# A 17-tap convolution by products at seven points, with plain float32 neighbour products

### What is the reference?

```python
h = relu(bn1(conv1d(xc, conv1_w, 0)))             # 1 tap, 128 -> 128 features
h = bn2(conv1d(h, conv2_w, 8))                    # 17 taps along the rows
x_conv = relu(h + xc)
s = x @ w_se.T + b_se                             # 3 columns
A = exp(-dist(s, s)) * adj
x_nmp = A @ relu(x @ w_msg.T + b_msg)
# GRU gates r, z, n from x_conv, x_nmp and x, then
x = layernorm(x + gru)                            # first layer
aggregated = adj @ x                              # second layer
h = (1 + eps) * x + aggregated
x = layernorm(x + relu(h @ W1 + b1) @ W2 + b2)
```

### What was edited?

A quad of four batches is convolved together, four outputs at a time. The transformed rows are evaluated at plus and minus 1, 2 and one half and at infinity; each point is a short convolution of five weight blocks (four at infinity) over 4 x 64 columns, and the point results are recombined on VectorE, with one copy on ScalarE for each pair of points. The tap combinations are made once at the start. The stationary and the moving operand of the neighbour product and the aggregate stay in plain float32, without splits; the last copy of the adjacency goes half to ScalarE. All loops are unrolled; x is loaded, transposed and put through the first convolution three pairs ahead, and the messages two pairs ahead. The statistics of both layer norms of an iteration are joined in one group of small operations. The start-up vectors are loaded as rows and transposed. The diff, cut:

```diff
-    PAD = TAPS // 4
-    MP = M + 2 * PAD
-    EVEN, ODD = (TAPS + 1) // 2, TAPS // 2
+    PAD = TAPS // 2
+    J = N // 4
+    JP = J + 5
+    HP = 4 * JP
+    VN = 4 * JP
+    HLEN = 4 * HP + 8
+    GLEN = 4 * HP + 4
+    HALF = 4 * J
+    AHEAD = 3
+    RING, NAT_RING, T_RING = 4, 3, 5
+    assert D == P and M == P and HID == 2 * P and TAPS == 17 and PAIRS % 2 == 0 and PAIRS >= 6
+    ALPHAS = (1.0, 2.0, 0.5)
+    LAMBDAS = tuple(1.0 / (2 * a * (a * a - b) * (a * a - c))
+            for a, b, c in ((1.0, 4.0, 0.25), (2.0, 1.0, 0.25), (0.5, 1.0, 4.0)))
+    INF = 6
+    FIRST = {minus(0): 0, plus(0): 4, minus(1): 12, plus(1): 16, minus(2): 20, plus(2): 24, INF: 28}
+POINT_BANK = {minus(0): CV, plus(0): GNI, minus(1): GNH, plus(1): CV, minus(2): GNI, plus(2): CV, INF: GNH}
...
@@ gpsimd
-    def adjT_second(n):
-        pool.wait_ge(adjT_hi_ready, n)
-        pool.tensor_tensor(adjT_lo[:], adjT[:], adjT_hi[:].bitcast(F32), ALU.subtract)\
-            .then_inc(adjT_lo_ready, 1)
+    taps = conv2_nat[:, :, 0:16].rearrange("o i (g b) -> o i g b", b=4)
+    pool.wait_ge(conv2_loaded, 16)
+    pool.tensor_tensor(pool_even, taps[:, :, :, 0], taps[:, :, :, 2], ALU.add).then_inc(pool_taps, 1)
+    pool.tensor_tensor(pool_odd, taps[:, :, :, 1], taps[:, :, :, 3], ALU.add).then_inc(pool_taps, 1)
+    pool.wait_ge(pool_taps, 2)
+    pool.tensor_tensor(u_nat[minus(0)], pool_even, pool_odd, ALU.subtract).then_inc(unit_ready, 1)
+    pool.wait_ge(bn_var, 1)
...
@@ scalar
-    def adjT_first(n):
-        act.wait_ge(adjT_ready, n)
-        act.activation(adjT_hi[:], adjT[:], ACT.Copy).then_inc(adjT_hi_ready, 1)
+    def v_first(q, g):
+        vs = slice(2 * g, min(2 * g + 2, 7))
+        act.wait_ge(v_ready, 4 * q + g + 1)
+        if q >= 1:
+            if g < 3:
+                act.wait_ge(plus_done, 3 * (q - 1) + g + 1)
+            else:
+                act.wait_ge(inf_done, q)
+        act.activation(v_hi[:, vs, :], v_t[:, vs, :], ACT.Copy).then_inc(v_hi_ready, 1)
+    def copy_minus(q, a):
+        act.wait_ge(minus_done, 3 * q + a + 1)
+        if 3 * q + a >= 1:
+            act.wait_ge(pm_ready, 3 * q + a)
+        act.activation(m_minus[:], ps[:, POINT_BANK[minus(a)], 0:HALF], ACT.Copy, scale=ALPHAS[a])\
+            .then_inc(minus_copied, 1)
+    def gate_hidden(i):
+        act.wait_ge(xgate_done, i + 1)
+        act.activation(ghn[:], ps[:, GNH, :], ACT.Identity, bias=cols[:, BHH + GATE_N:BHH + GATE_N + 1])\
+            .then_inc(ghn_ready, 1)
...
@@ vector
-    def x1_second(n, piece=WHOLE):
-        ts = tiles_of(piece)
-        dve.wait_ge(x1_hi_ready, n)
-        dve.tensor_tensor(x1_lo[:, ts], x1[:, ts], x1_hi[:, ts].bitcast(F32), ALU.subtract)\
-            .then_inc(x1_lo_ready, 1)
-    def split_u1(i):
-        dve.wait_ge(h1_ready, i + 2)
-        dve.tensor_copy(hs_hi[:, 0], hs[:, 1]).then_inc(u1_hi_ready, 1)
-        dve.wait_ge(u1_hi_ready, i + 2)
-        dve.tensor_tensor(hs_lo[:, 0], hs[:, 1], hs_hi[:, 0].bitcast(F32), ALU.subtract)\
-            .then_inc(u1_ready, 1)
-            dve.tensor_tensor(hs[:, 2], hs[:, 0], hs[:, 1], ALU.subtract)
-            dve.tensor_tensor(hs[:, 3, :, 0:MP - 1], hs[:, 0, :, 1:MP], hs[:, 1, :, 0:MP - 1],
-                              ALU.subtract).then_inc(diffs_ready, 1)
-            dve.tensor_tensor(amask_lo[:], amask[:], amask_hi[:].bitcast(F32), ALU.subtract)\
-                .then_inc(amask_ready, 1)
+    def weights_at(a):
+        alpha = ALPHAS[a]
+        taps = conv2_nat[:, :, 0:16].rearrange("o i (g b) -> o i g b", b=4)
+        dve.scalar_tensor_tensor(tap_even, taps[:, :, :, 2], alpha ** 2, taps[:, :, :, 0],
+                                 ALU.mult, ALU.add)
+        dve.scalar_tensor_tensor(tap_odd, taps[:, :, :, 3], alpha ** 2, taps[:, :, :, 1],
+                                 ALU.mult, ALU.add).then_inc(tap_terms, 1)
+        dve.wait_ge(tap_terms, a)
+        dve.scalar_tensor_tensor(u_nat[minus(a)], tap_odd, -alpha, tap_even,
+                                 ALU.mult, ALU.add).then_inc(u_ready, 1)
+        dve.scalar_tensor_tensor(u_nat[plus(a)], tap_odd, alpha, tap_even,
+                                 ALU.mult, ALU.add).then_inc(u_ready, 1)
+    def padded(tile, at, n=2):
+        return tile[:, at:at + 4 * VN].rearrange("c (j s) -> c j s", s=4)[:, :, 0:n]
+    def v_pair(q, a, step):
+        dve.wait_ge(v_step, step)
+        if q >= 1:
+            dve.wait_ge(v_split, 4 * (q - 1) + a + 1)
+        dve.scalar_tensor_tensor(v_t[:, plus(a), :], ev[:, :, 0], ALPHAS[a], ev[:, :, 1],
+                                 ALU.mult, ALU.add)
+        dve.scalar_tensor_tensor(v_t[:, minus(a), :], ev[:, :, 0], -ALPHAS[a], ev[:, :, 1],
+                                 ALU.mult, ALU.add).then_inc(v_ready, 1)
+    def v_unit_first(q):
+        dve.wait_ge(h1_ready, 2 * q + 2)
+        dve.tensor_tensor(g1[:], hs[:, 2:2 + GLEN], hs[:, 0:GLEN], ALU.subtract).then_inc(v_step, 1)
+        dve.scalar_tensor_tensor(ev[:], padded(hs, 2), -4.25, padded(hs, 4), ALU.mult, ALU.add)\
+            .then_inc(v_step, 1)
+        dve.wait_ge(v_step, STEPS * q + 2)
+        dve.tensor_tensor(ev[:], ev[:], padded(hs, 0), ALU.add).then_inc(v_step, 1)
+    def v_unit_last(q):
+        v_pair(q, 0, STEPS * q + 3)
+    def v_other(q, a):
+        dve.scalar_tensor_tensor(ev[:], padded(g1, 0), -0.25 if a == 1 else -4.0, padded(g1, 2),
+                                 ALU.mult, ALU.add).then_inc(v_step, 1)
+        v_pair(q, a, STEPS * q + 3 + a)
+    def v_infinite(q):
+        if q >= 1:
+            dve.wait_ge(v_split, 4 * q)
+        at = v_t[:, INF, :].unsqueeze(2)
+        dve.scalar_tensor_tensor(at, padded(g1, 2, 1), -4.25, padded(g1, 4, 1), ALU.mult, ALU.add)\
+            .then_inc(v_step, 1)
+        dve.wait_ge(v_step, STEPS * q + 6)
+        dve.tensor_tensor(at, at, padded(g1, 0, 1), ALU.add).then_inc(v_ready, 1)
+    def v_second(q, g):
+        vs = slice(2 * g, min(2 * g + 2, 7))
+        dve.wait_ge(v_hi_ready, 4 * q + g + 1)
+        dve.tensor_tensor(v_lo[:, vs, :], v_t[:, vs, :], v_hi[:, vs, :].bitcast(F32), ALU.subtract)\
+            .then_inc(v_split, 1)
+    def sums(q, p1):
+        return yc[q % 2][:].rearrange("c k (g j s) -> c (k g) j s", g=2 * BP, s=2)[:, :, :, p1]
+    def conv_out(q, a):
+        n = 3 * q + a + 1
+        alpha = ALPHAS[a]
+        m_plus = ps[:, POINT_BANK[plus(a)], 0:HALF].rearrange("c (b j) -> c b j", b=4)
+        m_min = m_minus[:].rearrange("c (b j) -> c b j", b=4)
+        dve.wait_ge(minus_copied, n)
+        dve.wait_ge(plus_done, n)
+        dve.scalar_tensor_tensor(m_pm[:, :, 0, :], m_min, -1.0 / alpha, m_plus, ALU.mult, ALU.add)
+        dve.scalar_tensor_tensor(m_pm[:, :, 1, :], m_plus, alpha, m_min, ALU.mult, ALU.add)\
+            .then_inc(pm_ready, 1)
+        if a == 0:
+            dve.wait_ge(xs_ready, 2 * q + 2)
+        if n == 1:
+            dve.wait_ge(ls_ready, 1)
+        dve.wait_ge(pm_ready, n)
+        if a > 0:
+            dve.wait_ge(y_added, n - 1)
+        pm = m_pm[:].rearrange("c b s j -> c (b s) j")
+        for p1 in range(2):
+            ins = dve.scalar_tensor_tensor(sums(q, p1), pm, ls[:, p1, a:a + 1], sums(q, p1),
+                                           ALU.mult, ALU.add)
+        ins.then_inc(y_added, 1)
+    def conv_out_infinite(q):
+        dve.wait_ge(inf_done, q + 1)
+        dve.wait_ge(y_added, 3 * q + 3)
+        at = yc[q % 2][:].rearrange("c k (b s j e) -> c (k b) s j e", b=BP, s=2, e=2)[:, :, 1, :, 1]
+        dve.scalar_tensor_tensor(at, ps[:, POINT_BANK[INF], 0:HALF].rearrange("c (b j) -> c b j", b=4),
+                                 bn_scale[:, 1:2], at, ALU.mult, ALU.add).then_inc(conv_added, 1)
+    def mask(i):
+        dve.wait_ge(adj_turned, i + 1)
+        dve.wait_ge(exp_ready, i + 1)
+        dve.tensor_tensor(amask[:], ps[:, DA:DB + 1, :], expd[:], ALU.mult).then_inc(amask_ready, 1)
+    def adj_diagonal(i):
+        if i == 0:
+            dve.wait_ge(eps_ready, 1)
+        dst = adjT[i % 2][:].rearrange("c b (s n) -> c b s n", s=4)[:, :, 0:4:3, :]
+        src = ps[:, DA:DB + 1, :].rearrange("c b (s n) -> c b s n", s=4)[:, :, 0:4:3, :]
+        dve.tensor_tensor(dst, src, diag[:].unsqueeze(1).unsqueeze(1).to_broadcast([P, BP, 2, P]), ALU.add)\
+            .then_inc(adj_diag_ready, 1)
...
@@ tensor
-    def parity_conv(dst, blocks, part, first, end):
-        for a in range(first, end):
-            ins = split_product(dst, blocks[a], hs_hi[:, part, :, a:a + M], hs_lo[:, part, :, a:a + M],
-                                a == 0, a == len(blocks) - 1)
-        return ins
+    def point(q, v):
+        groups = 4 if v == INF else 5
+        hi = v_hi[:, v, :].rearrange("c (b j) -> c b j", b=4)
+        lo = v_lo[:, v, :].rearrange("c (b j) -> c b j", b=4)
+        dst = ps[:, POINT_BANK[v], 0:HALF].rearrange("c (b j) -> c b j", b=4)
+        for g in range(groups):
+            block_ = W16 if g == 4 else FIRST[v] + g
```

(202 more changed lines are left out.)

1327 lines of the change are left out of this document (674 added, 653 removed).

### Where does the old version spend its time?

One profiled execution on the slowest core, in us unless ns is written; L12 is line 12 of the kernel. 1 busy time (PEld: TensorE's weight loads), 2 busy tenths in 40 slices (PEclk: granted clock), 3 DMA queues, 4 the chain that ended last, 5 costly groups with the idle time before them and its releaser, 6 DMA issues.

```text
span 468.9 us, 8240 instructions
## 1 busy us (share of the span) xinstructions
PE 441.0 (94%) x3019; PEld 401.1 (86%) x3019; DVE 354.4 (76%) x796; ACT 255.5 (54%) x447; POOL 195.4 (42%) x364
## 2 busy tenths in 40 slices
PE   3799899999999999999999999999999999999954
PEld 2698889899898989999898999989899998989843
DVE  1678669688786879778686978778797887869674
ACT  2435553746556464655646474664637366564543
POOL 4303525253452625354262436336252634526332
PEclk9899999999999999999999999999999999999997
DMA  6310010301102020200202010020202002010001
GB/s 165 115 46 24 23 47 1 91 0 41 49 0 89 0 89 0 64 26 0 89 0 89 0 67 22 13 76 0 89 0 77 13 26 64 0 67 1 24 0 45
DMA packets 17168, 19.15 MB, mean 41 GB/s; under 512 B 3299, under 2 KB 12902, under 8 KB 17030
## 3 DMA queue, kind: packets, MB, share of 16 engines
q1 hardware_dynamic: 16310, 17.77, 12.0%
q10 hardware_dynamic: 720, 1.12, 0.8%
q0 software_dynamic: 128, 0.13, 0.3%
HBM read 14.82 MB, written 4.19 MB: 41 GB/s over the span
## 4 chain that ended last, share of the span: by engine, by line
PE 59%; DVE 20%; POOL 12%; ACT 4%; DMA 2%; issue 2%; SPq 1%; DVEq 0%; POOLq 0%
PE ps L982 12%; PE ps L983 11%; PE ps L984 11%; DVE hs L867 4%; DVE r L852 4%; PE ps L1140 3%; PE ps L1043 3%; PE ps L1045 3%; PE ps L1044 3%; DVE u L854 3%; POOL lr L435 2%; DVE w L858 2%; PE ps L1128 2%; ACT r_t L627 2%; PE ps L1114 2%; DMA bn<-in_L_gnn_bn_m_dram 2%
## 5 line engine op out<-in xcount | busy, mean ns | idle before, releaser
L982 PE MATMUL ps<-hs_hi,w_hi 128*128 128x256 f32 x416 | 124.6, 300 | 0.9 <-DVE msg_pre L881 0.9
L984 PE MATMUL ps<-hs_hi,w_lo 128*128 128x256 f32 x416 | 117.9, 283 | 0.0
L983 PE MATMUL ps<-hs_lo,w_hi 128*128 128x256 f32 x416 | 117.7, 283 | 0.0
L467 POOL TENSOR_TENSOR adjT_lo<-adjT,adjT_hi 128x1024 fp32r<-128x1024 f32 x16 | 38.7, 2420 | 142.2 <-ACT adjT_hi L550 142.2
L982 PEld LDWEIGHTS ps<-hs_hi,w_hi 128*128 128x128 f32 x416 | 78.8, 190 | 4.8 <-DVE hs_lo L878 1.1
L983 PEld LDWEIGHTS ps<-hs_lo,w_hi 128*128 128x128 f32 x416 | 78.7, 189 | 0.0
L984 PEld LDWEIGHTS ps<-hs_hi,w_lo 128*128 128x128 f32 x416 | 78.6, 189 | 0.0
L486 POOL TENSOR_TENSOR d<-xT,n_t 128x512 f32<-128x512 f32 x15 | 20.4, 1358 | 41.3 <-ACT n_t L638 41.3
L653 ACT ACTIVATE msg_hi<-msg_pre 128x512 fp32r<-128x512 f32 x16 | 10.1, 632 | 46.2 <-DVE msg_pre L881 46.2
L797 DVE TENSOR_TENSOR amask<-ps,expd 128x1024 f32<-128x1024 f32 x16 | 19.6, 1224 | 20.5 <-PE ps L1140 20.5
L852 DVE TENSOR_SCALAR r<-r_t 128x512 f32<-128x512 f32 x16 | 16.5, 1034 | 22.5 <-ACT r_t L627 22.5
(11 more groups left out here) (172 smaller groups left out, 1281.1 us busy)
## 6 DMA issues: line engine op xcount, KB each, us to landing
adj_nat<-in_adj_dram SPq DMA_DIRECT2D x16, 512.0 KB, 3.6
x_nat<-in_x_dram SPq DMA_DIRECT2D x16, 256.0 KB, 2.7
out_dram<-out_nat SPq DMA_DIRECT2D x15, 256.0 KB, 2.2
conv_nat<-in_L_gnn_conv_w_dram ACTq DMA_DIRECT2D x1, 1088.0 KB, 5.7
ih_nat<-in_L_gnn_w_ih_dram SPq DMA_DIRECT2D x1, 384.0 KB, 7.7
gin<-in_L_gnn_W_dram SPq DMA_DIRECT2D x2, 128.0 KB, 6.1
out_dram<-last_out SPq DMA_DIRECT2D x2, 128.0 KB, 1.7
hh_nat<-in_L_gnn_w_hh_dram SPq DMA_DIRECT2D x1, 192.0 KB, 10.2
```

Of the source, the lines that this page charges most:

```text
L467: pool.tensor_tensor(adjT_lo[:], adjT[:], adjT_hi[:].bitcast(F32), ALU.subtract)\
L982: pe.matmul(dst, w_hi[:, block_, :], moving_hi, start=start, stop=False)
L983: pe.matmul(dst, w_hi[:, block_, :], moving_lo, start=False, stop=False)
L984: return pe.matmul(dst, w_lo[:, block_, :], moving_hi, start=False, stop=stop)
```

### What were the times without the change?

| quantity | before |
|---|---|
| median of 3 runs | 468.35 us (468.23 to 469.76) |
| span of the profiled execution | 468.9 us |
| TensorE (PE) busy | 441.0 us, 94% |
| VectorE (DVE) busy | 354.4 us, 76% |
| ScalarE (ACT) busy | 255.5 us, 54% |
| GpSimd (POOL) busy | 195.4 us, 42% |
| moved by DMA | 19.15 MB, mean 41 GB/s |

### Did it help?

The edit cost 9.1% of the run time.

The kernel after takes 511.94 us (median of 4 runs, 511.39 to 512.63) against 469.0 us for the kernel before beside it: 1.091 times as long, 95% interval 1.088 to 1.094. TensorE is busy for less time than before, and yet the span is 41 us longer. The page of the kernel after: span, busy us and share of each engine, and the granted clock in 40 slices.

The account below looks back on a forecast made before the run. TensorE was taken as the limit between start-up and tail: 2.5 us saved a pair, 40 us for sixteen, gave about 428 us; 8 us allowed for stalls and start-up made 436 us, range 424 to 453.

Parts of the forecast that it names:

- The work that TensorE loses: TensorE, each pair: 27 convolution matmuls dropped, 3.2 us; net gain 2.5 us after 0.7 us added by two plain float32 products.
- the dearer plain float32 products: Neighbour product and aggregate on TensorE: 1.8 us each where the three-way split took 1.44; two add 0.7 us a pair.
- the term of 8 us for stalls and start-up together: Allowance of 8 us for points waiting on PSUM banks that VectorE must empty and for weight combinations before the first point.
- VectorE's load: VectorE, each pair: some 22 us before, splits leaving and about 9 us coming, ending near 21 us in a pair of 24.
- The way to a slower kernel that I named: New VectorE operations at 1.39 us instead of 0.43, VectorE at 27 to 28 us a pair, about 485 us; slower: 0.05.

### Why was the prediction wrong?

The forecast was 436 us and faster; the kernel took 511.9 us against 469.0, slower by 9%. The main cause is the order of work on ScalarE: the scaling that makes x1, the first layer's output, stood behind a copy of the adjacency, and that copy waited for VectorE, so that TensorE's product of adjacency and x1 (the aggregate) came late. With that copy alone moved behind the scaling in odd pairs, the kernel took 476.9 us, 35 us less; moved in every pair, 467.5 us, 44 us less and 0.5% faster than the kernel before.

- **The work that TensorE loses was sized rightly.** Nine fewer weight blocks a pair, less the dearer plain float32 products, were put at 2.5 us a pair. At the full clock and without idle time, pairs 1 to 14 went from 26.9 to 24.3 us, 2.6 us; without the two last of them, from which work had moved to the start, the difference is 2.3 us. When the reorders took the waits away, pairs of 24.97 and 23.46 us were what remained, 24.2 on average, against the 24.4 us (26.9 less 2.5) that the sum stands on.
- **The step that failed is the term of 8 us for stalls and start-up together, which kept TensorE nearly full.** In pairs 1 to 14 TensorE idled 35.1 us in place of 2.0, and 12.3 us more went to the half clock that followed; start-up and the first pair took 73.9 us in place of 50.1; the last pair and the tail took 7.2 us more. These 76.3 us, less 35.3 us of work taken out of pairs 1 to 14, are the 41 us that the span grew. The order of ScalarE alone was worth 44 of them. The allowance was taken from how busy VectorE would be, and busy time said nothing here: ScalarE was 52% busy and held TensorE up.
- **Why the wait came where it did.** The point products are spread unevenly: an odd pair has one of them, an even pair two, between the transposes of the norm's input and the aggregate, so in an odd pair TensorE is there sooner. And the diff put the first recombination of point results and the mask on VectorE ahead of the adjacency, the copy of the adjacency on ScalarE behind that, and x1 behind the copy. The norm's shift, the last input of x1, was ready at 247.96 us in one such pair, and the scaling started at 251.44. The diff and the order of its lists showed this; I read the durations and not the order.
- **VectorE's load was sized rightly, and was not the limit.** Near 21 us a pair were forecast; it was busy 18.9 to 19.8 us in the pairs shown. With ScalarE, the start-up and two smaller things reordered and the same work on VectorE, a pair took 24.2 us and TensorE was busy for 48.32 of 48.43 us in two pairs of the middle. The way to a slower kernel that I named, new operations of 270 elements at 1.39 us each, did not come: 276 elements took 0.44 us (0.66 in two operations of a quad) and 1108 took 1.31. The kernel became slower for another reason than the one I priced.
- **The clock was left out.** The prediction had no term for it. After waits of 3 us TensorE's granted clock fell to half in six of the seven odd pairs from 1 to 13; in the seventh it stayed full after a wait as long, and that pair took 27.5 us where the others took 28.1 to 30.3. With the wait filled by twenty useless matmuls the clock stayed full and the kernel took 500.1 us, 12 us less. That is the Trainium skill's account on the page "TensorE: Matmul & The Clock Gate", section "Part 1: The HAM clock gate (the "warmup" mystery)": the slow state is the default, and activity releases it. The trace agrees: 0.89 in the mean of one odd pair with such a wait, 1.00 in the same pair with the wait filled.
- **The start-up was under-estimated, and for its order more than its amount.** Leaving the tap combinations out brought the end of the first pair forward by only 2.2 us. Reordering the start-up brought it forward by 6.4 us, and with ScalarE's new order and another order on VectorE in the first pair it ended at 60.0 us in place of 73.9. The kernel before ended it at 50.1; about 3 us of what is left is work moved ahead from later pairs. So even in the best order start-up, first pair and tail took 14 us more than before, and 8 us would have been too little for them alone.
- **The plain float32 products were slightly cheaper than I put them** (1.62 us in place of 1.8). With twelve float32r matmuls of other data in place of each, the kernel took 505.0 us, so in this kernel they were some 7 us of the loss at most. Unrolling cost nothing: the kernel before with its loops written out took 470.9 us against 470.7.
- **Open:** the tail. Pair 15 has no point products left to stand between its waits, since the points are done ahead, and 19.0 of its last 48 us were at the half clock, where the kernel before had 6.3 of 40.8. ScalarE's order made 3.8 of the 7.2 us, since with the copy moved in odd pairs, of which pair 15 is one, this stretch took 44.1 us. That the missing point products make the rest was read from the trace and not tried; every version with ScalarE reordered kept a tail of 44.0 to 45.3 us.

### What carries over to other kernels?

Where an engine is saturated, taking work from it uncovers the latency of every chain that its queue had hidden; read the order of each in-order queue up to the next thing the engine needs, and ask of each operation whether anything behind it is ready sooner and wanted sooner. A moved wait is not a removed one: one reorder on VectorE here took 0.65 us from even pairs and gave the same 0.65 us to odd ones, so judge a reorder by the sum over a whole period of the schedule. When a change that saves work comes out slower, look for such a queue before giving the change up: the same work, reordered, took 448.4 us, 0.953 of the kernel before.

### What did the runs show of the hardware that was not expected?

A wait of 3 us can cost half as much again: the waits in odd pairs, with their half clock, were worth 35 us when removed, 31 in pairs 1 to 13 and 4 in the last, and 12 of these were the clock's. Twenty useless matmuls in each wait made the kernel faster, 500.1 us in place of 511.9.

GpSimd slowed VectorE by more than it took over. With seven more 512-element operations on GpSimd at the start, VectorE operations of 512 elements took 1.51 and 2.03 us where they took 0.69 without; six of its operations became 5.0 us longer together, for 3.5 us of work that it no longer had, and the kernel lost 3 us. The Trainium skill, page "SBUF — State Buffer", section "SBUF: two separate sides", says that the two share a port pair, which GpSimd or a VectorE operation with two inputs in SBUF holds for a whole instruction while the other blocks. The trace agrees: the operation of 2.03 us ended at 19.26 us, 0.56 us after the GpSimd operation of 1.86 us beside it, which ended at 18.70.

A plain float32 matmul of 256 columns took 0.41 us (1.62 us for four) against 0.12 us for one in float32r, 3.4 times as long.
